# Probability products in five gaps of the schedule instead of nine, in a layernorm, attention and expert kernel

## The diff under test

The ten parts of a step are placed in five gaps (4, 6, 7, 10 and gap 0 of the next step) instead of nine (3, 4, 5, 6, 7, 9, 10, 11 and 0). Order and number of the products stay as they are, and so do the clusters, the miscellaneous products and every semaphore wait.

```diff
     PV_PARTS = [[0], [1, 7], [2, 6], [3, 5], [4]]
-    PV_GAP = {3: [(0, 0, 0)], 4: [(0, 0, 1)], 5: [(0, 0, 2)], 6: [(0, 0, 3)], 7: [(0, 0, 4)],
-              9: [(0, 1, 0)], 10: [(0, 1, 1)], 11: [(0, 1, 2)], 0: [(-1, 1, 3), (-1, 1, 4)]}
+    PV_GAP = {4: [(0, 0, 0), (0, 0, 1)], 6: [(0, 0, 2), (0, 0, 3)], 7: [(0, 0, 4)],
+              10: [(0, 1, 0), (0, 1, 1)], 0: [(-1, 1, 2), (-1, 1, 3), (-1, 1, 4)]}
```

## What the kernel has to compute

```python
xn = _layernorm(x, axis=-1)
# attention on xn: q, k, v; rope(q), rope(k); then per head
scores = jnp.einsum('bhqd,bhkd->bhqk', q, k) * scale
scores = jnp.where(causal, scores, jnp.finfo(scores.dtype).min)
attn = jax.nn.softmax(scores, axis=-1)
out = jnp.einsum('bhqk,bhkd->bhqd', attn, v)
# expert on xn
h = jax.nn.relu(jnp.einsum('bnh,bhf->bnf', x, w1) + c1[:, None, :])
out = jnp.einsum('bnf,bfh->bnh', h, w2) + c2[:, None, :]
x = x + attention(xn) + expert(xn)
```

## Where the time went without the edit

| | before |
|---|---|
| time, median of 3 runs | 627.29 us (625.9 to 630.22) |
| profiled execution, its own time | 627.7 us |
| its span | 626.0 us |
| PE busy | 572.8 us (92%) |
| DVE busy | 499.2 us (80%) |
| POOL busy | 466.9 us (75%) |
| ACT busy | 399.5 us (64%) |

### One profiled run, no edit

The page is one execution under the profiler, slowest core; times in us unless marked ns, Lnnn a source line. Parts: engine busy times, 40 slices in busy tenths (PEclk is TensorE's granted clock), DMA queues, the critical chain, the costliest instruction groups (busy, mean ns, idle before and its releaser), DMA issues. The chain is left out here.

```text
span 626.0 us, 23400 instructions
## 1 busy us (share of the span) xinstructions
PE 572.8 (92%) x9068; PEld 331.9 (53%) x9068; DVE 499.2 (80%) x1007; ACT 399.5 (64%) x516; POOL 466.9 (75%) x797
## 2 busy tenths in 40 slices
PE   2577899999999999999999998999999999989885
PEld 2354464655656465655556464555646565544533
DVE  4579889889888798889788896988888888868712
ACT  1322676668676766768576775857676676656592
POOL 3745587879797888879787887879788585853464
PEclk9695799999999999999999998999999999999999
DMA  5434444454545455454445455454445445353121
GB/s 132 111 111 113 106 118 138 116 164 129 154 119 147 137 140 167 118 173 123 130 129 165 132 136 155 109 165 126 143 126 156 142 115 162 91 149 88 57 58 51
DMA packets 90023, 79.85 MB, mean 128 GB/s; under 512 B 26158, under 2 KB 73774, under 8 KB 89902
## 3 DMA queue, kind: packets, MB, share of 16 engines
q1 hardware_dynamic: 82026, 69.96, 40.7%
q10 hardware_dynamic: 7888, 8.39, 3.9%
HBM read 52.40 MB, written 25.13 MB: 124 GB/s over the span
## 5 line engine op out<-in xcount | busy, mean ns | idle before, releaser
L1078 DVE TENSOR_REDUCE block_max<-ring_ps 128x16 f32<-128x1024 f32 x288 | 341.0, 1214 | 34.3 <-PE ring_ps L814 32.9
L625 ACT ACTIVATE probs<-ring_ps 128x1024 f32<-128x1024 f32 x288 | 283.9, 1024 | 102.8 <-PE ring_ps L775 96.4
L492 POOL TENSOR_SCALAR_AFFINE_SELECT probs<-probs 64x256 f32<-64x256 f32 x512 | 202.9, 413 | 93.9 <-ACT probs L625 67.0
L839 PE MATMUL pv_ps<-probs,v_pad 128*32 128x512 f32 (+7 forms) x2048 | 155.9, 416 | 2.3 <-POOL probs L492 2.1
L775 PE MATMUL ring_ps<-q_stack,k_stack 51*64 51x512 bf16 (+7 forms) x2048 | 116.2, 290 | 11.7 <-DVE block_max L1078 5.3
L814 PE MATMUL ring_ps<-k_stack,q_stack 48*64 48x512 bf16 (+7 forms) x2048 | 117.5, 291 | 0.0
L839 PEld LDWEIGHTS pv_ps<-probs,v_pad 128*32 128x32 f32 x2048 | 52.5, 109 | 77.1 <-issue 54.5
L805 PE MATMUL ring_ps<-mask 64*64 64x128 bf16 (+1 forms) x1152 | 68.9, 225 | 11.4 <-DVE block_max L1078 4.0
L775 PEld LDWEIGHTS ring_ps<-q_stack,k_stack 51*64 51x64 bf16 x2048 | 47.5, 106 | 58.2 <-issue 49.1
L645 ACT ACTIVATE hT<-misc_ps,b_sb 128x512 f32<-128x512 f32 x64 | 44.0, 687 | 42.2 <-PE misc_ps L877 42.2
L805 PEld LDWEIGHTS ring_ps<-mask 64*64 64x64 bf16 x1152 | 35.6, 106 | 55.4 <-issue 47.2
(11 more groups left out here) (81 smaller groups left out, 661.5 us busy)
## 6 DMA issues: line engine op xcount, KB each, us to landing
w_sb<-in_L_ffn_W_dram SPq DMA_DIRECT2D x32, 256.0 KB, 2.9
pv_dram<-pv_sb ACTq DMA_DIRECT2D x30, 256.0 KB
q_parts_dram<-parts SPq DMA_DIRECT2D x32, 192.0 KB, 2.8
k_parts_dram<-parts SPq DMA_DIRECT2D x32, 192.0 KB, 2.9
q_stack<-q_parts_dram SPq DMA_DIRECT2D x64, 96.0 KB
k_stack<-k_parts_dram SPq DMA_DIRECT2D x64, 96.0 KB
x_in<-in_L_attn_x_dram SPq DMA_DIRECT2D x16, 256.0 KB, 4.0
q_stack<-q_parts_dram SPq DMA_DIRECT2D x64, 64.0 KB
```

The costliest lines, as they stand in the source:

```text
L492: pool.affine_select(out=view, in_=view, compare_op=ALU.is_ge, fill=0.0, base=0, pattern=[[0, view.shape[1]], [1, KB]], channel_multiplier ...
L625: nc.scalar.activation(probs[:, k % 9, :], scores_buf(k)[:, :], ACT.Exp, scale=SCALE)\
L839: last = nc.tensor.matmul(pv_ps[32 * p:32 * p + 32, KB * j:S], v_pad[par][:, j, PH * half + p, :], probs[:, ch, col:col + S - KB * j], sta ...
L1078: nc.vector.tensor_reduce(block_max[:, k // 9, k % 9, :], max_buf(k)[:, :].rearrange("q (a c) -> q a c", c=KB), AX.X, ALU.max).then_inc(bl ...
```

## Forecast, written ahead of the run

The prediction took TensorE, 92% busy, to bound the kernel where the change acts. New waits of 36 to 48 us less 11.5 us of saved block ends left 25 to 37 us: 655 us, range 638 to 669 us.

## Measured

Run time went up by 4.6%.

| | before | after |
|---|---|---|
| time, median of 4 runs each | 626.6 us (624.07 to 630.22) | 654.98 us (653.28 to 659.04) |
| ratio, 95% interval | | 1.0458 (1.0386 to 1.0529) |
| profiled execution, its own time | 627.7 us | 653.28 us |
| its span | 626.0 us | 651.4 us |

What follows compares the result with a forecast made beforehand.

Steps and rivals of the forecast that it cites:

- The saved block ends: On TensorE: four blocks fewer in each of 16 elements, about 0.18 us each, 64 x 0.18 = 11.5 us less.
- The waits: Behind gaps 3, 5, 9, 11: TensorE waits for second maximum, 0.6 to 0.8 us each, 36 to 48 us in all.
- What is given back: On TensorE: already existing waits may swallow a little of the 25 to 37 us net loss; no size given.
- the growing gaps: Gaps 4, 6, 10 and 0, which grow, had no such wait to give back.
- Gap 11: Loses its products behind an odd cluster with two maximum products; a wait of 0.6 to 0.8 us, like gaps 3, 5, 9.
- The other side: VectorE and ScalarE run far enough ahead, only saved block ends count: about 616 us; faster by over 1% had 0.10.

## Afterwards

### Why the prediction was right, and where its sum was off

The prediction gave 655 us, between 638 and 669 us; the measured time is 654.98 us. The main cause is the one it named: TensorE waits for VectorE's block maxima. Ahead of each gap TensorE issues a cluster of three products into a ring of three PSUM buffers, from which VectorE takes block maxima. Gaps 3, 5, 9 and 11 follow a cluster with two products for maxima and no longer hold a probability product, so TensorE comes to the third operation of the next cluster before the second maximum is taken. These waits are 37.3 us in the trace of after and 5.3 us before. With reductions over half of the columns, 686 ns instead of 1216 ns, the change costs about 1 us (619.43 against 618.1 us) and not 28 us. That the forecast met the median so closely is luck: three terms of its sum were off in size, and the errors cancelled.

**The saved block ends.** The prediction took 0.18 us for each of 64 separate blocks of probability products, 11.5 us. Blocks of 512, 1024 and 1280 columns take 1.00, 1.86 and 2.30 us from start to next start, so the term is 0.14 us and 64 of them 9 us. It was mis-sized because it was read from the lengths of records that overlap the next operation. The Trainium skill, "TensorEngine Tiling (Array Packing)", section "Key Properties", says that a change of the tiling mode drains the engine. The trace fits: these products run on 128x32 tiles between work on 64x64 and 128x128 tiles, and pay 0.14 us for each separate block. That the drain is what costs it is not shown.

**The waits.** The prediction took 0.6 to 0.8 us for each of the four gaps, 2.4 to 3.2 us an element. Measured in gaps 3, 5, 9 and 11 were 0.93, 0.72, 0.84 and 0.94 us, 3.43 us: this term of the sum was too small. At gap 3 the prediction let the score product start as soon as the second reduction ends; it starts about 0.2 us later. Over 15 elements 3.43 us make 51 us, an estimate.

**What is given back.** The prediction let waits that existed already swallow "a little" and said that the growing gaps had none to give. The two terms above leave 51 - 9 = 42 us; the measured loss is 28 us. So some 14 us, about 0.9 us an element, come back. Most of it is seen in two places. The first is the cluster behind gap 11, which before already waited in some elements. One of these waits, larger than most:

```profile
310.62 0.41 PE L775 MATMUL ring_ps<-q_stack,k_stack 51*64 51x512 bf16 x4
312.01 0.22 PE L805 MATMUL ring_ps<-mask 64*64 64x64 bf16 x4 [0.97 <-issue]
...
312.26 0.41 PE L775 MATMUL ring_ps<-q_stack,k_stack 51*64 51x512 bf16 x4
```

The third operation of this cluster comes 1.64 us after its first, where 0.49 us is the undisturbed time. Over twelve steps in the middle of the trace such waits have a mean of 0.5 us; after, the wait for the second maximum takes their place. The second is the score product behind gap 6, one of those that grow: before, it waited for a block maximum (from 330.37 to 330.86, 0.49 us from the start of the operation ahead of it), and after, the step takes 0.22 us. Its mean over the same steps is 0.3 us. Together that is 0.8 us an element, some 12 of the 14 us. So this step of the prediction failed: what is given back was far more than "a little", and one growing gap did have such a wait. It offset the waits that were sized too small.

**Gap 11.** The prediction gave it the same mechanism as the other three, and in the whole change the third operation behind it does start right behind the second maximum. But the product there had hidden a second wait. With this gap alone emptied the kernel took 643.5 us, ratio 1.0273, with 15.1 us of waits for the transfers of the rows of maxima (the score maxima that a transfer puts beside the queries), where the kernel before has 1.3 us. In the whole change 4.7 us of them are seen. The prediction did not have this wait.

**The other side.** That VectorE and ScalarE run far enough ahead for the waits not to arise (616 us) did not come about: in one element of the trace of after the second maximum kept TensorE waiting until 335.93, and from 336.9 VectorE itself idled for 2.2 us, until a projection that TensorE made behind its joined product.

The Trainium skill, "Perfetto Trace Analysis", section "Optimization Strategy", says that a gap which repeats on the engine that should be saturated can mean that there is too little SBUF or PSUM for the next tile. Here the repeated gap of 0.44 us in the records is a wait for one of three PSUM buffers, in line with that; a fourth buffer was not tried.

### What to carry to other kernels

In an interleaved schedule, filler work on the engine that bounds the kernel is also the time in which another engine empties the ring of buffers. Before moving it, count from the trace what the ring's reader still has to do when the next buffer is wanted, stretch by stretch. An average of 80% busy for that reader does not show it. Merging paid here only where the reader and the transfers had slack: with block maxima over half of the columns and gap 11 left filled, three block ends fewer an element brought the ratio to the kernel before, with its full maxima, from 0.990 to 0.981 (618.1 and 615.2 us), with intervals that only just part.

### What the runs showed of the hardware

A pause of TensorE cost more than its own length. With the probability product of gap 11 alone moved into the next gap 0, one element had TensorE waiting 2.13 us for the rows of maxima. Busy times by stretch (us and count for PE, PEld, DVE, ACT, POOL, then the granted clock, the DMA share and GB/s), and lines of PE:

```profile
240.00:244.00 4.00, 3.69 (x59) 2.39 (x51) 3.34 (x7) 2.59 (x4) 2.43 (x7) 1.00 0.32 102
244.00:246.00 2.00, 0.18 (x4) 0.14 (x4) 0.88 (x1) 0.41 (x1) 1.34 (x4) 1.00 0.65 208
246.00:250.00 4.00, 3.91 (x27) 1.53 (x27) 2.55 (x10) 2.05 (x2) 2.64 (x5) 0.52 0.66 178
250.00:254.00 4.00, 4.00 (x64) 1.88 (x56) 0.29 (x1) 0.60 (x1) 4.00 (x5) 0.63 0.34 110
254.00:258.00 4.00, 3.73 (x62) 1.97 (x58) 3.88 (x7) 3.43 (x4) 0.31 (x1) 1.00 0.45 139
```

```profile
245.82 0.41 PE L775 MATMUL ring_ps<-q_stack,k_stack 51*64 51x512 bf16 x4 [2.13 <-DMA q_stack<-m_parts]
...
248.95 4.34 PE L839 MATMUL pv_ps<-probs,v_pad 128*32 128x384 f32 x40
253.22 0.22 PE L805 MATMUL ring_ps<-mask 64*64 64x64 bf16 x4
```

The granted clock is 1.00 up to the pause and near the lower of its two levels (1.2 of 2.4 GHz) behind it, then 1.00 again. The joined product in that stretch took 4.34 us, where the same one took 2.37 us in the trace of after. From the score product behind the pause to the end of the joined product it is 7.40 us here (245.82 to 253.22) and 4.22 us in the trace of after (324.00 to 328.22). So a wait of about 2 us was followed by another 3.2 us of loss.
